# Engine orders from new step durations, two plans of tiles moved behind the row maxima, mean squares of batches 1 to 3 on GpSimd

## The chip, the cores and the metric

The kernel runs on one core of one Trainium2 chip. The metric is the device time of one execution in microseconds (us); the median of several runs is compared. Engines are named as the profile names them: PE is TensorE, DVE is VectorE, ACT is ScalarE, POOL is GpSimd, SP is the queue engine that issues most DMAs.

## The reference

The input x has 4 batches of 512 rows of 256 numbers. Four layers follow one another, each added to its input after a layer norm: an attention, a mixture of experts, a linear memory, and the same mixture of experts again.

```python
x = x + attn_a(layernorm(x), ...)
x = x + ffn(layernorm(x), Wr, Wg, Wu, Wd)
x = x + attn_b(layernorm(x), ...)
x = x + ffn(layernorm(x), Wr, Wg, Wu, Wd)
```

The attention has 16 query heads in 4 groups (one key and value head for each), a head size of 16, float16 projections with a bias, an RMS norm of each query and key head (`x * rsqrt(mean(x*x) + 1e-6) * scale`), rotary embedding, and a causal softmax:

```python
logits = einsum('btgrh,bsgh->bgrts', qg, k) * head_scale
probs = softmax(where(causal, logits, min), axis=-1).astype(float16)
out = einsum('bgrts,bsgh->btgrh', probs, v)
```

The mixture of experts sends each row to the 2 of 8 experts with the largest router values, weights them by a softmax over these, and computes `silu(x Wg) * (x Wu)` times `Wd` with a hidden size of 176. The memory layer has 16 heads and 4 banks of 16 by 16 memories; `elu(q) + 1` is multiplied with each, normalized, and the banks are mixed by a softmax.

## The kernel before

Everything a core does is first listed as steps on the host, put in an order for each engine, and then written out as one instruction stream for each engine. Class `Work` (line 81) does this. `add` (line 94) registers a step: its engine, a rank (a due time; smaller goes first), its planned duration, the steps that must have finished (`after`), those that must have been issued (`behind`), what its DMA takes to land (`lands`), the PSUM banks that it may fill (`banks`) and the step that empties its bank again (`emptied`). `order` (line 108) then plays the program forward in planned time: it takes the step that can start first, looks at all steps of the same engine that can start within `PATIENCE` times that step's duration, and issues the one of lowest rank. `HOP` is the planned time for a signal from one engine to another. The result is a fixed order for each engine (`ORDER`) and a PSUM bank for each matmul step (`PLACE`). On the chip every engine follows its order and waits by semaphores, so a step that waits holds all that stand behind it on its engine.

The attention works on units: one of 4 batches, one of 4 groups, and one of 11 pieces of a group's heads and row tiles (`UNITS`, line 75), 44 units a batch. For a unit, `first` (lines 896 and 898) puts scores into a bank, VectorE takes the row maxima (line 1327), and after all 11 units of a group `shift` (lines 1338 and 1339) writes the negative maxima into the queries. `shiftedT` (line 905) turns these, and `second` (lines 919 and 921) computes the transposed scores again, now shifted; ScalarE takes the exponential (line 1176), and `values` (line 934) multiplies with the values. `normalize` (lines 1348 and 1349) divides.

The front of a batch (function `front`) runs beside the units of the batch before: layer norm, projections (`qkv`), and then, for batches 1 to 3, on GpSimd `sines`, `cosines`, `rotate`, `keys` and `queries`; for batch 0 VectorE does most of it. The mean squares of the heads (lines 1298 and 1299) are on VectorE for all four batches: one reduction of 1280 squares to 80 sums, and one scaling. ScalarE turns them into inverse roots, and keys and queries need these. SP then copies the turned keys into a block layout by 4 DMAs for a group (`place_keys`, line 784).

Behind a batch's units come `back` (output projection), `norm` and `route`: the router, the choice of two experts, and 8 scatters of rows into the experts' regions, issued by GpSimd (line 1691). For batches 0 to 2 all matmuls of `front`, `back`, `norm` and `route` share PSUM bank 7.

The rows of a region are worked through in tiles of 128 rows, 39 tiles in three stages: tiles 0 to 8 need the scatters of batches 0 and 1, tiles 9 to 16 those of batch 2 as well, the rest those of batch 3. For each stage `release` adds a `count` matmul (line 1002) and a plan in 4 parts on VectorE (3 in the last stage; lines 1438 to 1514), some twenty small operations that write each tile's expert and rows. SP then loads tiles (line 814) into 8 buffers; each tile is turned (line 1010), multiplied by gate and up weights (line 1029), by way of ScalarE and VectorE (lines 1537 and 1541) turned again (line 1038), multiplied down (line 1046) and scattered back by GpSimd (line 1706).

Ranks of the first layers go by units: `unit(u)` is 1.25 u, and `tail` is 220.

Of the kernel before, what the change touches and what calls it, by code (L numbers as in the profile page):

```python
# [7 lines left out]
ALU = mybir.AluOpType  # L8
# [74 lines left out]
class Work:  # L83
# [5 lines left out]
    HOP, PATIENCE = 0.2, 0.2  # L89
# [4 lines left out]
    def add(self, engine, rank, time, kind, *a, after=(), behind=(), lands=0.0, banks=(), emptied=None):  # L94
        self.steps[engine, kind, *a] = (rank, time, tuple(after), tuple(behind), lands, banks, emptied)
# [12 lines left out]
    def order(self):  # L108
# [11 lines left out]
        while ready:  # L120
# [57 lines left out]
def rotates(b):  # L178

    return POOL if b else DVE  # L180


def front(w, b, ranks):
# [3 lines left out]
    for h in range(2):  # L187
        w.add(DVE, r(), 1.3, "f_stats", b, h, after=[(SP, "load_x")] + ([(POOL, "f_pow", b - 1), (DVE, "queries", 0)] if b else []))
    w.add(POOL, r(), 1.1, "f_pow", b, after=[(DVE, "f_stats", b, 0), (DVE, "f_stats", b, 1)]
          + [(ACTE, "f_apply", b - 1, NT - 1)] * (b > 0))  # L190
    w.add(DVE, r(), 0.2, "f_scale", b, after=[(POOL, "f_pow", b)] + [(ACTE, "f_apply", b - 1, NT - 1)] * (b > 0))
    for i in range(NT):
        w.add(ACTE, r(), 0.6, "f_apply", b, i, after=[(DVE, "f_scale", b)] + [(PE, "f_turn", b - 1)] * (b > 0)
              + [(ACTE, "f_apply", b, i - 1)] * (i > 0))
    w.add(PE, r(), 0.5, "f_turn", b, after=[(ACTE, "f_apply", b, NT - 1), (DVE, "constants")],
          banks=m, emptied=(ACTE, "f_turn", b))
    w.add(ACTE, r(), 1.05, "f_turn", b, after=[(PE, "f_turn", b)] + [(PE, "qkv", b - 1, NT - 1)] * (b > 0))
    for i in range(NT):
        w.add(PE, r(), 0.5, "qkv", b, i, after=[(ACTE, "f_turn", b), (ACTE, "constants"), (ACTE, "bias"), (POOL, "presets")]
              + [(PE, "qkv", b, i - 1)] * (i > 0), banks=m, emptied=(ACTE, "qkv", b, i))  # L200
        w.add(ACTE, r(), 0.66, "qkv", b, i, after=[(PE, "qkv", b, i)] + [(ACTE, "qkv", b, i - 1)] * (i > 0)
# [5 lines left out]
    w.add(POOL, r(), 3.2, "sines", b, after=made + [(POOL, "constants")] + last)  # L207
    w.add(e, r(), (3.0, 1.7)[b == 0], "cosines", b, after=made + [(POOL, "constants")] + last)
# [3 lines left out]
    w.add(e, r(), (3.0, 1.5)[b == 0], "rotate", b, after=[(POOL, "sines", b), (e, "cosines", b)])  # L212
    w.add(POOL, r(), 0.3, "clear", b, after=old + [(POOL, "presets"), (DVE, "presets")])
    w.add(e, r(), (0.7, 0.45)[b == 0], "keys", b, after=[(ACTE, "inv_rms", b), (e, "rotate", b), (POOL, "presets")]
          + [(PE, "keysT", b - 1)] * (b > 0))
    w.add(PE, r(), 0.25, "keysT", b, after=[(e, "keys", b)], banks=m, emptied=(ACTE, "keysT", b))
    w.add(ACTE, r(), 0.6, "keysT", b, after=[(PE, "keysT", b)]
          + [(SP, "place_keys", b - 2, g) for g in range(NG) if b >= 2])
    for g in range(NG):
        w.add(SP, r(), 0.9 if b == g == 0 else 1.8, "place_keys", b, g, after=[(ACTE, "keysT", b)] + [(PE, "second", b - 1, g, NU - 1)] * (b > 0),  # L220
              behind=[(SP, "place_keys", b, g - 1)] * (g > 0), lands=1.8)
    w.add(e, r(), (2.4, 1.25)[b == 0], "queries", b, after=[(ACTE, "inv_rms", b), (e, "rotate", b), (e, "keys", b),
# [3 lines left out]
    for n in range(2):  # L226
# [3 lines left out]
        w.add(ACTE, r(), 1.05, "queriesT", b, n, after=[(PE, "queriesT", b, n)]  # L230
# [3 lines left out]
def scores(w, b, unit):  # L234

    for g in range(NG):
        for n, (i, r0, nr) in enumerate(UNITS):
# [4 lines left out]
            w.add(PE, early, 0.21 * columns + 0.06 * nr, "first", b, g, n,  # L242
# [1543 lines left out]
```

## Time and profile before

| | |
|---|---|
| median of 3 runs | 614.28 us (613.52 to 617.08) |
| the profiled execution | 611.46 us |
| its span, first to last instruction | 609.7 us |
| mean granted TensorE clock | 0.918 |
| PE busy | 515.3 us, 85% of the span |
| DVE busy | 381.6 us, 63% |
| ACT busy | 273.5 us, 45% |
| POOL busy | 233.1 us, 38% |

The profile is of one execution. Start times count from the first instruction. The first units begin near 30 us, the last maxima of the attention end near 230, the first mixture of experts runs until about 340, the memory layer until about 480, and the second mixture of experts until the end. The granted clock is given as a share of 2.4 GHz; a stretch of 0.5 is one at 1.2 GHz. Matmuls are pipelined, so that the shown time of one includes some of its neighbour's.

### The profile page before, as it was taken

To read this page: it belongs to the slowest core of one execution; us is meant where nothing else is said; L and a number is where in the kernel's file an instruction comes from. 1 tells how busy PE (TensorE), PEld (TensorE's weight loads), DVE (VectorE), ACT (ScalarE), POOL (GpSimd) and SP (SyncE) were. 2 spreads that over 40 slices of the span, in tenths; PEclk is the share of its full clock that TensorE was granted. 3 is DMA by queue.
4 is the path that set the end of the run, shared out by engine and by line. 5 is a ranking of instruction groups with operands and counts; after the bars stand their busy time and mean duration, and the time that the engine had idled before them with its cause. 6 is when DMAs were issued, how large, how long until landed. Compare 5 with 4: busy or idle time off the path is not lost.

```text
span 609.7 us, 10879 instructions
## 1 busy us (share of the span) xinstructions
PE 515.3 (85%) x3399; PEld 343.7 (56%) x3399; DVE 381.6 (63%) x1096; ACT 273.5 (45%) x625; POOL 233.1 (38%) x249
## 2 busy tenths in 40 slices
PE   7798989888968959969999797999976987999970
PEld 4445545545635626746777554567735765677640
DVE  3799998658859783573444635777667564344462
ACT  3567977656836638522343430742321431334310
POOL 5406043335050050354434265257264445233320
PEclk9999998968979969988999998999969897899975
DMA  9860000200122110244333383310132235233673
GB/s 336 347 156 13 17 10 32 76 27 16 48 79 79 38 69 1 92 127 157 105 105 114 105 162 61 69 45 27 53 118 85 75 120 179 91 100 113 183 242 120
DMA packets 43591, 60.83 MB, mean 100 GB/s; under 512 B 5648, under 2 KB 38096, under 8 KB 42768
## 3 DMA queue, kind: packets, MB, share of 16 engines
q1 hardware_dynamic: 33552, 38.30, 20.2%
q0 software_dynamic: 9984, 21.83, 11.8%
q8 instruction: 29, 0.48, 0.3%
q14 instruction: 26, 0.21, 0.1%
HBM read 28.89 MB, written 25.00 MB: 88 GB/s over the span
## 4 chain that ended last, share of the span: by engine, by line
PE 45%; issue 8%; DVE 5%; DMA 5%; POOL 2%; another core or an unknown queue 2%; ACT 1%; SPq 0%; POOLq 0%; ACTq 0%; DVEq 0%
PE PS L1029 13%; PE PS L1046 9%; PE PS L1075 4%; DMA ys<-yo,xin 3%; PE PS L1010 3%; PE PS L1084 3%; PE PS L1092 2%; PE PS L1038 2%; PE PS L978 2%; PE PS L919 2%; PE PS L967 1%; DMA xin<-xs 1%; POOL xall L1700 1%; PE PS L896 1%
## 5 line engine op out<-in xcount | busy, mean ns | idle before, releaser
L1706 POOL DMA_INDIRECT ys<-yo,xin x78 | 75.6, 969 | 140.4 <-DVE yo L1550 134.4
L1327 DVE TENSOR_REDUCE smax<-PS 128x1 f32<-128x512 f32 (+3 forms) x176 | 104.2, 635 | 20.9 <-PE PS L898 11.8
L1029 PE MATMUL PS<-wexp,xTt 128*128 x312 | 113.3, 489 | 1.3 <-ACT xTt L1214 0.8
L1176 ACT ACTIVATE prob<-PS 128x512 f16<-128x512 f32 (+1 forms) x176 | 92.6, 559 | 33.7 <-PE PS L921 26.1
L1691 POOL DMA_INDIRECT xs<-xn,pos x64 | 63.1, 986 | 74.4 <-DVE pos L1424 57.2
L1046 PE MATMUL PS<-wexp,hT 88*128 x312 | 84.7, 397 | 2.3 <-ACT hT L1226 2.3
L1537 DVE SCALAR_TENSOR_TENSOR sg<-th,PS 128x176 f32<-128x176 f32 x78 | 26.2, 336 | 89.5 <-ACT th L1220 73.2
L919 PE MATMUL PS<-qT,kbd 128*128 128x512 f16 (+3 forms) x256 | 67.4, 320 | 5.6 <-ACT prob L1176 2.9
L896 PE MATMUL PS<-kbd,qT 128*128 128x512 f16 (+1 forms) x176 | 63.5, 377 | 8.2 <-DVE smax L1327 5.6
L1029 PEld LDWEIGHTS PS<-wexp,xTt 128*128 128x128 f32 x312 | 57.5, 203 | 21.8 <-issue 5.5
L1046 PEld LDWEIGHTS PS<-wexp,hT 88*128 88x128 f32 x312 | 57.9, 197 | 16.3 <-issue 5.0
L1220 ACT ACTIVATE th<-PS 128x176 f32<-128x176 f32 x78 | 24.7, 317 | 75.7 <-PE PS L1029 61.0
L1226 ACT ACTIVATE hT<-PS 88x256 f32<-88x256 f32 x78 | 29.5, 379 | 51.1 <-PE PS L1038 35.6
L1550 DVE TENSOR_SCALAR yo<-PS,xin 128x256 f32<-128x256 f32 x78 | 37.3, 481 | 23.2 <-PE PS L1046 16.5
L934 PEld LDWEIGHTS PS<-vaug,prob 128*128 128x128 f16 x640 | 36.0, 99 | 26.8 <-issue 11.5
L934 PE MATMUL PS<-vaug,prob 128*128 128x17 f16 x640 | 42.5, 173 | 7.6 <-issue 5.4
L1038 PE MATMUL PS<-first_rows,hf 128*88 128x128 f32 x156 | 32.1, 290 | 19.5 <-DVE hf L1541 14.1
L921 PE MATMUL PS<-ident_b,mask_b 128*128 128x128 bf16 (+2 forms) x176 | 45.0, 255 | 0.0
L898 PE MATMUL PS<-mask_b,ident_b 128*128 128x128 bf16 (+2 forms) x176 | 44.0, 250 | 0.0
L1075 PE MATMUL PS<-late_rows,qT 128*128 128x512 f32 x64 | 36.2, 667 | 6.8 <-DVE qa L1576 6.0
L1214 ACT ACTIVATE xTt<-PS 128x256 f32<-128x256 f32 x78 | 28.8, 379 | 28.8 <-PE PS L1010 28.0
L1038 PEld LDWEIGHTS PS<-first_rows,hf 128*88 128x88 f32 x156 | 19.3, 130 | 36.2 <-DVE hf L1541 16.4
(199 smaller groups left out, 843.3 us busy)
## 6 DMA issues: line engine op xcount, KB each, us to landing
xin<-xs SPq DMA_DIRECT2D x78, 129.0 KB
kbd<-ys SPq DMA_DIRECT2D x10, 512.0 KB
wexp<-in_experts SPq DMA_DIRECT2D x4, 1216.0 KB, 18.4
xs<-zeros SPq DMA_DIRECT2D x32, 129.0 KB
xn<-xn SPq DMA_DIRECT2D x8, 512.0 KB, 3.6
xall<-ys POOLq DMA_DIRECT2D x6, 512.0 KB, 6.0
xall<-in_x SPq DMA_DIRECT2D x4, 512.0 KB, 7.5
out<-xall SPq DMA_DIRECT2D x4, 512.0 KB
```

The lines of the kernel that those rows point to most:

```text
L896: pe.matmul(o, qT1[:, b % 2, g, i * P:(i + 1) * P], kbd[:, g, r0:r0 + nr, 0:w], start=True, stop=False, skip_group_check=True)
L919: pe.matmul(o[:, k], kbd[:, g, r0 + k, j * P:(j + 1) * P], qT2[:, g % 2, j * P:S], start=(k == 0), stop=False, skip_group_check=True)
L921: pe.matmul(o[:, :, 0:P], mask_b[:], ident_b[:].unsqueeze(1).to_broadcast([P, nr, P]), start=False, stop=True, skip_group_check=True).then ...
L934: mm = pe.matmul(o[:, i, r0 + k], prob[:, u % NPR, k * w + (i - j) * P:k * w + (i - j + 1) * P], vaug[:, b, j, g], start=(n == 0 and k == ...
L1029: mm = pe.matmul(PS[:, bank, 0:2 * FI], xTt[:, j % NXT, kc * P:(kc + 1) * P], wexp[:, bass.ds(expert[f, j], 1), kc * 2 * FI:(kc + 1) * 2 * FI]
L1038: mm = pe.transpose(PS[0:FH, bank, c * P:(c + 1) * P], hf[:, j % 2, c * FH:(c + 1) * FH], ident_f)
L1046: mm = pe.matmul(PS[:, bank, 0:D], hT[:, j % 2, c * P:(c + 1) * P], wexp[0:FH, bass.ds(expert[f, j], 1), DOWN + c * D:DOWN + (c + 1) * D] ...
L1075: pe.matmul(PS[:, bank], sig[:, b % 2, kc, i * P:(i + 1) * P], late["mem"][:, kc], start=True, stop=True).then_inc(filled[bank], 1)
L1176: act.activation(prob[:, u % NPR, 0:nr * w], PS[:, bank, 0:nr * w], ACT.Exp, scale=ATT_SCALE)\
L1327: dve.tensor_reduce(smax[:, i, REP * g + r0:REP * g + r0 + nr], PS[:, bank, 0:nr * w].rearrange("p (r w) -> p r w", r=nr), AX.X, ALU.max). ...
L1691: pool.indirect_dma_start(xs[f], bass.IndirectOffsetOnAxis(pos[:, f, b, i, k:k + 1], axis=0), xn[:, b % 2, i, k], None).then_inc(scattered ...
L1706: pool.indirect_dma_start(ys[f], bass.IndirectOffsetOnAxis(xin[:, j % NXIN, D + 1:D + 2].bitcast(I32), axis=0), yo[:, j % NYO], None).then ...
```

## The change

Three things are changed. The planner's constants and nearly all planned durations get new values: `HOP` falls from 0.2 to 0.05 (0.25 towards GpSimd), each engine gets a `TAIL` by which a step's end comes later, and `PATIENCE` falls from 0.2 to 0.1. The ranks of the first two releases of the first mixture of experts (stages 0 and 1) become larger. And the mean squares of batches 1 to 3 go from VectorE to GpSimd, as three additions of halves in place, a fourth that writes the sums, and the scaling. No other step is added or removed, apart from the filler matmuls before 30 us (line 840), whose number the planner works out. The functions `front`, `scores`, `back`, `norm`, `route`, `release`, `tile`, `combine`, `memory` and `plan_work` have new numbers throughout; one or two lines of each kind stand here.

```diff
-    HOP, PATIENCE = 0.2, 0.2
+    HOP, PATIENCE = 0.05, 0.1
+    TAIL = {"PE": 0.16, "ACT": 0.1, "DVE": 0.09, "POOL": 0.04, "SP": 0.0}
+    SLOW_HOP = 0.25
...
-        self.steps[engine, kind, *a] = (rank, time, tuple(after), tuple(behind), lands, banks, emptied)
+        self.steps[engine, kind, *a] = (rank, time, tuple(after), tuple(behind), lands + self.TAIL[engine], banks, emptied)
...
-                    ready[u] = max([ends[p] + (self.HOP if p[0] != u[0] else 0.0) for p in self.steps[u][2]]
+                    hop = self.SLOW_HOP if u[0] == POOL else self.HOP
+                    ready[u] = max([ends[p] + (hop if p[0] != u[0] else 0.0) for p in self.steps[u][2]]
...
-    w.add(ACTE, r(), 1.3, "square", b, after=made + [(DVE, "mean_square", b - 1)] * (b > 0))
-    w.add(DVE, r(), 1.8, "mean_square", b, after=[(ACTE, "square", b)])
-    w.add(ACTE, r(), 0.6, "inv_rms", b, after=[(DVE, "mean_square", b)] + last)
+    w.add(ACTE, r(), 1.17, "square", b, after=made + [(rotates(b - 1), "mean_square", b - 1)] * (b > 0))
+    w.add(e, r(), (4.2, 1.7)[b == 0], "mean_square", b, after=[(ACTE, "square", b)])
+    w.add(ACTE, r(), 0.48, "inv_rms", b, after=[(e, "mean_square", b)] + last)
...
-            w.add(DVE, early, 0.16 + 0.54 * columns, "first", b, g, n, after=[(PE, "first", b, g, n)])
-            w.add(PE, late, 0.27 * columns, "second", b, g, n,
+            w.add(DVE, early, 0.08 + 0.52 * columns, "first", b, g, n, after=[(PE, "first", b, g, n)])
+            w.add(PE, late, 0.215 * columns + 0.057 * nr, "second", b, g, n,
...
-    for part, time in enumerate((1.6, 1.7 if n == LAST else 1.2, 1.7 if n == LAST else 1.2, 1.4)[:4 - (n == LAST)]):
+    for part, time in enumerate((1.4, 1.7 if n == LAST else 1.2, 1.7 if n == LAST else 1.2, 1.95)[:4 - (n == LAST)]):
...
-    w.add(PE, t(0), 1.28, "gate_up", f, j, after=[(ACTE, "xT", f, j), (SP, "load_late")] + follow(PE, "gate_up"),
+    w.add(PE, t(0), 1.19, "gate_up", f, j, after=[(ACTE, "xT", f, j), (SP, "load_late")] + follow(PE, "gate_up"),
...
-    release(w, 0, 0, unit(BU * (B - 1) + 8), M_BANKS)
-    release(w, 0, 1, unit(BU * (B - 1) + 28), M_BANKS)
+    release(w, 0, 0, unit(BU * B - 2), M_BANKS)
+    release(w, 0, 1, unit(BU * B + 2), M_BANKS)
     release(w, 0, 2, tail + 2, TAIL_BANKS)
...
+                    elif kind == "mean_square":
+                        (b,) = a
+                        pool.wait_ge(squared, b + 1)
+                        halves = sq[:].rearrange("p i h d -> p (i h) d")
+                        for n in (HD // 2, HD // 4, HD // 8):
+                            link(pool.tensor_tensor(halves[:, :, 0:n], halves[:, :, 0:n], halves[:, :, n:2 * n], ALU.add))
+                        link(pool.tensor_tensor(ms[:], halves[:, :, 0], halves[:, :, 1], ALU.add))
+                        pool.tensor_scalar(msv[:], ms[:], 1.0 / HD, RMS_EPS, ALU.mult, ALU.add).then_inc(ms_ready, 1)
```

## Rows read from the trace of the kernel before

**Rows 1.** The page, chain that ended last: share of the span by engine.
```profile
PE 45%; issue 8%; DVE 5%; DMA 5%; POOL 2%; another core or an unknown queue 2%; ACT 1%; SPq 0%; POOLq 0%; ACTq 0%; DVEq 0%
```

**Rows 2.** Busy time by stretch (columns in the first line).
```profile
core 0: us, PE busy (x) PEld busy (x) DVE busy (x) ACT busy (x) POOL busy (x), PEclk, DMA share, GB/s
...
30.00:80.00 50.00, 46.05 (x473) 26.63 (x472) 46.68 (x99) 38.61 (x78) 12.46 (x11) 1.00 0.23 60
...
222.00:227.00 5.00, 4.98 (x30) 2.46 (x29) 3.70 (x8) 2.67 (x5) 2.65 (x3) 0.52 0.29 106
...
286.00:333.00 47.00, 46.99 (x230) 35.38 (x229) 20.90 (x56) 18.70 (x58) 18.75 (x20) 1.00 0.36 108
```

**Rows 3.** TensorE's timeline: start, length, then in brackets idle time before and releaser.
```profile
50.28 0.40 PE L905 MATMUL PS<-ident_h,qa 128*128 128x128 f16 x4 [1.83 <-DVE qa L1339]
...
89.71 0.39 PE L896 MATMUL PS<-kbd,qT 128*128 128x512 f16 x1 [1.82 <-DVE smax L1327]
...
144.75 0.42 PE L919 MATMUL PS<-qT,kbd 128*128 128x384 f16 x1 [1.72 <-ACT prob L1176]
...
178.12 0.27 PE L934 MATMUL PS<-vaug,prob 128*128 128x17 f16 x4 [3.48 <-issue]
...
190.00 0.39 PE L896 MATMUL PS<-kbd,qT 128*128 128x512 f16 x1 [1.46 <-DVE smax L1327]
...
221.87 0.61 PE L905 MATMUL PS<-ident_h,qa 128*128 128x128 f16 x4 [5.71 <-issue]
...
272.36 0.66 PE L1038 MATMUL PS<-first_rows,hf 128*88 128x128 f32 x2 [5.17 <-DVE hf L1541]
```

**Rows 4.** VectorE's timeline: mean squares, one shift, the first maxima of batch 1.
```profile
45.50 1.48 DVE L1298 TENSOR_REDUCE ms<-sq 128x80 f32<-128x1280 f32 x1
47.01 0.34 DVE L1299 TENSOR_SCALAR msv<-ms 128x80 f32<-128x80 f32 x1
...
48.05 1.51 DVE L1338 TENSOR_SCALAR qa<-smax 128x16 f16<-128x16 f32 x1
...
65.79 1.88 DVE L1327 TENSOR_REDUCE smax<-PS 128x1 f32<-128x512 f32 x3
...
87.49 1.57 DVE L1299 TENSOR_SCALAR msv<-ms 128x80 f32<-128x80 f32 x1
...
141.44 2.28 DVE L1299 TENSOR_SCALAR msv<-ms 128x80 f32<-128x80 f32 x1
```

**Rows 5.** VectorE's timeline: first and last step of plan one, plan two, last shift.
```profile
184.47 0.15 DVE L1438 TENSOR_SCALAR pl_tmp<-PS 128x8 f32<-128x8 f32 x1
...
189.05 0.17 DVE L1506 TENSOR_TENSOR pl_hi<-pl_lo 128x7 f32<-128x7 f32 x1
...
215.57 0.16 DVE L1438 TENSOR_SCALAR pl_tmp<-PS 128x8 f32<-128x8 f32 x1
...
221.59 0.23 DVE L1339 SCALAR_TENSOR_TENSOR qa<-smax,qa 128x16 f16<-128x16 f32 x1
...
230.55 0.23 DVE L1339 SCALAR_TENSOR_TENSOR qa<-smax,qa 128x16 f16<-128x16 f32 x1
```

**Rows 6.** GpSimd's timeline, front of batch 1.
```profile
47.37 2.13 POOL L1647 TENSOR_TENSOR rota<-qk,rope 128x1024 f32<-128x1024 f16 x1
...
50.22 2.90 POOL L1650 TENSOR_TENSOR rota<-rota,rotb 128x1280 f32<-128x1280 f32 x1
```

**Rows 7.** SP's timeline: issue of keys of batch 1 and of the first tiles.
```profile
56.25 5.83 SPq L784 DMA_DIRECT2D kbd<-kT  x8
...
191.09 4.32 SPq L814 DMA_DIRECT2D xin<-xs  x8
```

**Rows 8.** DMA issues from 180 to 290: count, size of one, median us to landing.
```profile
kbd<-kT SPq DMA_DIRECT2D x4, 32.0 KB, 1.8
```

**Rows 9.** Timelines of GpSimd and ScalarE during the scatters of batch 1.
```profile
167.50 1.06 POOL L1691 DMA_INDIRECT xs<-xn,pos  x1 [13.96 <-DVE pos L1424]
...
177.47 0.60 ACT L1176 ACTIVATE prob<-PS 128x512 f16<-128x512 f32 x1 [3.70 <-remote]
```

**Rows 10.** Groups of instructions: count, busy us, mean ns of one, idle before.
```profile
L1176 ACT ACTIVATE prob<-PS 128x512 f16<-128x512 f32 (+1 forms) x176 | 92.6, 559 | 33.7 <-PE PS L921 26.1
```

More of the change, by code:

```diff
@@ L213, in front @@
-    w.add(POOL, r(), 0.3, "clear", b, after=old + [(POOL, "presets"), (DVE, "presets")])
-    w.add(e, r(), (0.7, 0.45)[b == 0], "keys", b, after=[(ACTE, "inv_rms", b), (e, "rotate", b), (POOL, "presets")]
+    w.add(POOL, r(), 4.2, "sines", b, after=made + [(POOL, "constants")] + last)
+    w.add(e, r(), (2.8, 2.4)[b == 0], "cosines", b, after=made + [(POOL, "constants")] + last)
+    w.add(ACTE, r(), 1.17, "square", b, after=made + [(rotates(b - 1), "mean_square", b - 1)] * (b > 0))
+    w.add(e, r(), (4.2, 1.7)[b == 0], "mean_square", b, after=[(ACTE, "square", b)])
@@ L215, in front @@
+    w.add(ACTE, r(), 0.48, "inv_rms", b, after=[(e, "mean_square", b)] + last)
+    w.add(e, r(), (2.9, 1.48)[b == 0], "rotate", b, after=[(POOL, "sines", b), (e, "cosines", b)])
+    w.add(POOL, r(), 0.15, "clear", b, after=old + [(POOL, "presets"), (DVE, "presets")])
+    w.add(e, r(), (0.6, 0.34)[b == 0], "keys", b, after=[(ACTE, "inv_rms", b), (e, "rotate", b), (POOL, "presets")]
           + [(PE, "keysT", b - 1)] * (b > 0))
-    w.add(PE, r(), 0.25, "keysT", b, after=[(e, "keys", b)], banks=m, emptied=(ACTE, "keysT", b))
@@ L217, in front @@
-    w.add(ACTE, r(), 0.6, "keysT", b, after=[(PE, "keysT", b)]
+    w.add(PE, r(), 0.23, "keysT", b, after=[(e, "keys", b)], banks=m, emptied=(ACTE, "keysT", b))
+    w.add(ACTE, r(), 0.5, "keysT", b, after=[(PE, "keysT", b)]
           + [(SP, "place_keys", b - 2, g) for g in range(NG) if b >= 2])
     for g in range(NG):
-        w.add(SP, r(), 0.9 if b == g == 0 else 1.8, "place_keys", b, g, after=[(ACTE, "keysT", b)] + [(PE, "second", b - 1, g, NU - 1)] * (b > 0),
+        w.add(SP, r(), 1.2 if b == g == 0 else 2.4, "place_keys", b, g, after=[(ACTE, "keysT", b)] + [(PE, "second", b - 1, g, NU - 1)] * (b > 0),
@@ L256, in scores @@
         t = unit(BU * b + NU * (g + 1) - 0.5)
-        w.add(DVE, t, 0.5, "shift", b, g, after=[(DVE, "first", b, g, n) for n in range(NU)])
+        w.add(DVE, t, 0.4, "shift", b, g, after=[(DVE, "first", b, g, n) for n in range(NU)])
         last = NG * b + g - 2
-        w.add(PE, t, 0.25, "shiftedT", b, g, after=[(DVE, "shift", b, g)]
+        w.add(PE, t, 0.23, "shiftedT", b, g, after=[(DVE, "shift", b, g)]
               + ([(PE, "second", *divmod(last, NG), NU - 1)] if last >= 0 else []),
               banks=S_BANKS, emptied=(ACTE, "shiftedT", b, g))
-        w.add(ACTE, t, 0.6, "shiftedT", b, g, after=[(PE, "shiftedT", b, g)])
-        w.add(DVE, unit(BU * b + NU * (g + 2) + LAG), 0.75, "normalize", b, g, after=[(PE, "values", b, g, NU - 1)]
+        w.add(ACTE, t, 0.5, "shiftedT", b, g, after=[(PE, "shiftedT", b, g)])
+        w.add(DVE, unit(BU * b + NU * (g + 2) + LAG), 0.65, "normalize", b, g, after=[(PE, "values", b, g, NU - 1)]
               + [(PE, "outT", b - 1)] * (b > 0 and g == 0))
@@ L297, in norm @@
                [(DVE, "mem_out", b, 2 * n), (DVE, "mem_out", b, 2 * n + 1)])[s]
-        w.add(DVE, r(), 1.3, "stats", s, b, n, after=src + ([(POOL, "pow", *last), (DVE, "scale", *last)] if last else []))
-    w.add(POOL, r(), 1.1, "pow", s, b, after=[(DVE, "stats", s, b, n) for n in range(2)]
+        w.add(DVE, r(), 1.15, "stats", s, b, n, after=src + ([(POOL, "pow", *last), (DVE, "scale", *last)] if last else []))
+    w.add(POOL, r(), 1.03, "pow", s, b, after=[(DVE, "stats", s, b, n) for n in range(2)]
           + ([(ACTE, "apply", *last, NT - 1)] if last else []))
-    w.add(DVE, r(), 0.2, "scale", s, b, after=[(POOL, "pow", s, b)] + ([(ACTE, "apply", *last, NT - 1)] if last else []))
+    w.add(DVE, r(), 0.1, "scale", s, b, after=[(POOL, "pow", s, b)] + ([(ACTE, "apply", *last, NT - 1)] if last else []))
     if s == 1:
@@ L376, in tile @@
+    w.add(PE, t(2), 0.87, "down", f, j, after=[(ACTE, "hidden", f, j)] + follow(PE, "down"), banks=banks["Y"],
           emptied=(DVE, "down", f, j))
-    w.add(DVE, t(2), 0.5, "down", f, j, after=[(PE, "down", f, j)]
+    w.add(DVE, t(2), 0.4, "down", f, j, after=[(PE, "down", f, j)]
           + ([(POOL, "down", *tile_before(f, j, NYO))] if j >= NYO or f else [(DVE, "banks")]))
-    w.add(POOL, t(2), 1.25, "down", f, j, after=[(DVE, "down", f, j)], behind=follow(POOL, "down"), lands=2.5)
+    w.add(POOL, t(2), 1.2, "down", f, j, after=[(DVE, "down", f, j)], behind=follow(POOL, "down"), lands=2.5)
@@ L399, in combine @@
     for h in range(2 * (n is not None)):
-        w.add(DVE, rank, 1.4, "join", f, b, h, after=[(SP, "fetch", f, b, k) for k in range(2)],
+        w.add(DVE, rank, 1.34, "join", f, b, h, after=[(SP, "fetch", f, b, k) for k in range(2)],
               behind=[(DVE, "join", f, b, 0)] * h)
```

104 lines of the change are left out of this document (50 added, 54 removed).

## The prediction

> **What bounds the kernel now.** I read the chain of waits first: TensorE carries 45% of it and "issue" 8%, so the end is set by TensorE and by the holes in its work [rows 1]. Then the busy time by stretch. In the expert tiles TensorE is full, 46.99 of 47 us, with VectorE at 20.90 [rows 2]: nothing that reorders work can shorten that stretch. In the attention VectorE is as full, 46.68 of 50 us, beside a TensorE at 46.05 [rows 2]: the row maxima (line 1327) sit between the two score matmuls of every unit, so whatever else VectorE does there pushes TensorE. The change acts in the attention, so I listed TensorE's holes [rows 3] and looked up on VectorE's timeline what it did in each. Five of the seven follow a piece that the change moves: 1.83 us up to 50.28 (a mean square, then a late shift), 1.82 up to 89.71 and 1.72 up to 144.75 (mean squares), 1.46 up to 190.00 (the first plan), 5.71 up to 221.87 (the second plan) [rows 3 to 5]. After some of these holes the granted clock falls to 1.2 GHz: from 222 to 227 it is 0.52, and the same four transposes (line 905) take 0.61 us instead of 0.40 [rows 2, 3].
>
> **Sum and medians.** The durations come from an execution of 611.46 us whose span is 609.7, so 1.8 us lie around it; the median of the three runs is 614.28. I work out a difference and take it from the median.
>
> **Part 1: mean squares of batches 1 to 3 from VectorE to GpSimd.** Removed from VectorE are three reductions of 1.48 us and the scalings behind them, 0.34, 1.57 and 2.28: 8.6 us [rows 4]. Not all of it is path: the TensorE holes behind them sum to 1.83 + 1.82 + 1.72 = 5.4 us [rows 3]. Added on GpSimd are four halving additions over 640, 320, 160 and 80 elements and a scaling of 80, each waiting for the one before. GpSimd adds 1280 elements in 2.90 us [rows 6], so 1280 at that rate make 2.9 us at least; five starts at an assumed 0.2 make 3.9, and the diff's own figure is 4.2. I take 4.0. It lies between sines and keys on GpSimd. The units of batch 1 begin at 65.8 and the last shift is over at 230.8 [rows 4, 5]: 55 us a batch, so batches 2 and 3 begin near 121 and 176, more than 25 us after their scalings at 87.5 and 141.4 [rows 4], and 4 us more on GpSimd are hidden. For batch 1 they hardly are. Its keys go out on SP from 56.25, eight sends in 5.83 us, so the first group's four are issued by 59.2 and land 1.8 us later, at 61 [rows 7, 8]; TensorE wants them at about 65. So 4 us of cover stand against 4.0 of delay and a batch that begins up to 1.8 earlier: cost 0 to 2. I take 5.0 us of gain for the part, the 5.4 of the holes less a little of that. Its ends are -1 (a loss: only the delay) and 8.6.
>
> Against this part speaks that the same scaling of 80 numbers took 0.34, 1.57 and 2.28 us, and a shift's first step 1.51; that one ends at 49.56, and the GpSimd pass beside it at 49.50 [rows 4, 6]. So some VectorE steps wait out a GpSimd pass. SBUF of the Trainium skill (Who interferes with whom) says that `tensor_reduce` never contends on trn2, while `tensor_scalar` and steps with two SBUF inputs do, for the other's whole instruction. By that the reductions that go were harmless and 12 us of GpSimd work that come are not: if each of the three batches' shifts met the longest new pass (1.5 us), the sum would be 4.5 us worse, 608.0 instead of 603.5. The rows agree about the scaling. My sum keeps 5.0, because the three scalings that go had themselves lost 3.2 us in this way (1.57 and 2.28 less twice 0.34) [rows 4].
>
> **Part 2: the first plan, from line 1438 on.** It holds VectorE from 184.47 to 189.22 with one maximum of 0.6 inside, so 4.1 us in a stretch of maxima; TensorE's hole is 1.46 [rows 3, 5]. Gain 2.0, ends 1.0 and 4.1. Its count matmul fills PSUM bank 7 until the plan's first part has read it, and outT of batch 2 needs that bank next; I cost this at nothing, since the plan takes any idle place on VectorE, and it is rival (d) if it doesn't.
>
> **Part 3: the second plan.** It begins at 215.57 and the group's shift, behind it, is over at 221.82; TensorE has nothing else [rows 5]. That is 5.71 us of hole, then from 222 to 226.6 half clock, 2.3 us of lost work [rows 2, 3]: upper end 8.0. The lower end comes from elsewhere. While the eight scatters of batch 1 run, from 167.50, TensorE and ScalarE wait for one another with no releaser in the view: ScalarE 3.70 us, TensorE 3.48 [rows 3, 9]. Batch 2's scatters follow the choice at 215 and so lie under this plan. If they do what batch 1's did, a hole of that size stays, and with the clock the part is worth 0.5. I take 6.5, near the upper end, since in the stretch from 222 to 227 TensorE is busy 4.98 of 5 us [rows 2] with half of those scatters still to come.
>
> **Part 4: what the moved plans cost where they land.** Ranks 217.5 and 222.5 put them at the end of the maxima (the last unit has 218.75). VectorE has little to do there, and the two plans (4.1 + 5.8 = 9.9 us) run beside the last eleven `second` units, which ScalarE paces at 0.56 us, 6.2 us in all [rows 10]. But the first tile now waits for plan (4.1), for SP's issue, 1.9 us after the plan's end (189.22 to 191.09), and for a transfer of 129 KB; 32 KB land in 1.8, and I put 2.3 [rows 5, 7, 8]. That is 8.3 us after the last maximum, where the loads stood ready some 35 us ahead. Less 6.2 of units it leaves 2.1, and 0.6 more because TensorE isn't full while ScalarE paces it: cost 2.7. Ends 0 (the plans find idle places on VectorE earlier) and 9.5 (all of the 8.3, and half a clock loss of 2.3). Batch 3's own steps on VectorE stand behind the plans at worst for one piece, 1.4 us, inside these ends.
>
> **Part 5: the planner's new durations and hops.** They reorder every queue. In full stretches that can give nothing [rows 2]. Elsewhere the ranks keep the worst holes: the last plan still goes ahead of tiles, as in the 5.17 us up to 272.36 [rows 3]. No row prices a new order; I take 0, and bound it by that hole with most of its clock loss, 7 us either way.
>
> **Sum.** -5.0 - 2.0 - 6.5 + 2.7 + 0 = -10.8. The profiled execution would take 600.7, and the median 614.3 - 10.8 = 603.5 us.
>
> **Rivals.**
> (a) The scatters' waits take the place of the second plan. For it: the holes of batch 1's burst [rows 3, 9]. Against it: the full 222 to 227 [rows 2]. Part 3 shrinks to 0.5: -4.8, so 609.5.
> (b) Slower: the first tile waits on the path. Place: between the last maximum and the first load. Price 9.5, if TensorE runs dry while VectorE plans and the clock falls. It decides once the attention gives back less than that: with parts 1 to 3 at 1, 1 and 0.5 the sum is +7.0, so 621. For it: a cover of 35 us is gone. Against it: it needs low ends in three parts at once.
> (c) The new order also closes holes behind the attention: -10.8 - 7, so 596.5.
> (d) The change doesn't do what it says: the planner leaves no engine idle beyond its patience, so plan pieces slip in among the maxima, or bank 7 holds batch 2's steps up until they do, and batch 1's keys come late. Parts 1 and 2 give 2, part 3 gives 1, part 4 costs 0: 611.3.
>
> **How the numbers follow.** Forecast 0.54 (its own range 598 to 609), (a) 0.17, (b) 0.08, (c) 0.12, (d) 0.09. What a measurement of this kernel can tell from no change is about 0.5%, 3.1 us: 611.2 to 617.4. Faster: the forecast, (c), four fifths of (a), 0.80. Same: the rest of (a) and most of (d), 0.13. Slower: nearly all of (b), 0.07. The range reaches from 592, below (c) by most of its uncertainty, to 613, which takes in (a) and (d) and leaves out (b).
>
> **What would show it.** Right: no mean square on VectorE after batch 0; no hole near 48, 88 or 143 that follows VectorE; the last shift some 13 us sooner, near 217; plans behind it; the first tile about 9 us after it. Wrong: holes of 3 us or more in the third burst of scatters (a); TensorE idle over 5 us with a fallen clock before the first tile (b); TensorE waiting for batch 1's keys; the span from the first tile to the end longer by over 5 us.

## The result, and the profile of the changed kernel

| | before | after |
|---|---|---|
| median, first sitting | 614.45 us (10 runs) | 601.99 us (597.18 to 604.71, 10 runs) |
| ratio, 95% interval | | 0.9793 (0.9749 to 0.9837) |
| the profiled execution, its span | 611.46, 609.7 us | 601.7, 599.9 us |
| mean granted TensorE clock | 0.918 | 0.938 |
| PE, DVE, POOL busy | 515.3, 381.6, 233.1 us | 511.4, 372.8, 242.5 us |
| the changed kernel in a second sitting | 614.12 us | 601.46 us, ratio 0.9800 (0.9751 to 0.9849) |

12.5 us sooner; 10.8 were forecast (603.5). The total came near. Under it, one term was sized far too large, one cost didn't come where it was put, and a gain of the new durations, if it is one, was not foreseen. A sitting is a group of runs taken together on one chip. Ratios are of fast runs alone, medians of all runs. Differences in us below are differences of ratios times 614.4, unless medians are named.

Where the time went is read best at the end of the attention, which isn't the last shift but the last probabilities that ScalarE makes. ScalarE's timeline, kernel before:

```profile
242.72 0.60 ACT L1176 ACTIVATE prob<-PS 128x512 f16<-128x512 f32 x1 [0.68 <-PE PS L921]
```

The same for the changed kernel (its lines are numbered 5 higher; behind the new step in GpSimd's part, 13 higher):

```profile
233.40 0.60 ACT L1181 ACTIVATE prob<-PS 128x512 f16<-128x512 f32 x1
```

At that point both kernels have multiplied three tiles of the first experts by the gate and up weights, and one of them by the down weights. So the attention gave 9.3 us. From there to the end of VectorE's last step it is 363.0 us before and 362.7 after: between these two executions nothing is given back and nothing is won behind the attention. The two lie 9.8 us apart (611.46 and 601.7), the medians 12.5; where the other 2.7 us go, these profiles do not show.

Counted by the matmuls started from 29 us on, the changed kernel is 2.0 us ahead at the 600th (95.5 against 97.5), 7.4 at the 1000th (139.7 against 147.2), 9.4 at the 1400th (185.2 against 194.6) and 9.9 at the 1800th (235.0 against 244.9). The mix of matmuls behind a count differs a little, but nearly all of the lead is there before the last shift.

The last shift came 18.1 us sooner (212.19 against 230.31), the first tile 19.7 (213.03 against 232.69). Half of that is lost again at once. From the first tile to the last probabilities both kernels run these three tiles and the `second` matmuls of the last eleven units (16 of line 919). Busy time in that stretch, before:

```profile
232.69:242.72 10.03, 10.03 (x87) 6.90 (x88) 2.58 (x8) 8.15 (x19) 0.00 (x0) 1.00 0.01 2
```

and after (columns as in [rows 2]):

```profile
213.03:233.40 20.37, 14.60 (x107) 9.16 (x108) 8.81 (x40) 9.71 (x21) 8.72 (x9) 0.83 0.19 67
```

It takes 10.3 us longer: TensorE is idle for 5.8, and busy for 4.6 more, with a clock of 0.83 and 20 more matmuls. GpSimd, at rest before, sends its third burst of scatters there. VectorE makes the second plan there too, and the first tile has to wait for it: line 1542 takes up at 217.74 what ScalarE had ready at 214.83, where the kernel before waits 0.03 us. The scatters and not the plan seem to cost most of it. From the second step of the last shift to the last probabilities it is 12.2 us before and 21.0 after; in the kernel with spaced scatters below, whose plan also begins right behind the last shift, it is 12.2 again.

The page's chain of waits, shares by engine, answers to [rows 1]:

```profile
PE 21%; DVE 3%; DMA 3%; issue 2%; another core or an unknown queue 2%; SPq 1%; ACT 0%; POOL 0%; POOLq 0%; DVEq 0%; ACTq 0%
```

It holds only a third of the span here, so it isn't compared further; the stretches are read instead.

TensorE's timeline, changed kernel, beside [rows 3]:

```profile
50.14 0.40 PE L910 MATMUL PS<-ident_h,qa 128*128 128x128 f16 x4 [1.16 <-DVE qa L1344]
...
94.04 0.34 PE L901 MATMUL PS<-kbd,qT 128*128 128x384 f16 x1 [1.59 <-DVE smax L1332]
...
143.87 0.34 PE L901 MATMUL PS<-kbd,qT 128*128 128x384 f16 x1 [1.20 <-DVE smax L1332]
...
180.33 0.61 PE L924 MATMUL PS<-qT,kbd 128*128 128x512 f16 x1 [4.33 <-issue]
...
213.03 1.45 PE L1034 MATMUL PS<-wexp,xTt 128*128 x4 [0.61 <-ACT xTt L1219]
...
224.94 0.34 PE L924 MATMUL PS<-qT,kbd 128*128 128x384 f16 x1 [1.61 <-issue]
...
227.84 0.50 PE L924 MATMUL PS<-qT,kbd 128*128 128x384 f16 x1 [2.44 <-ACT prob L1181]
...
272.98 1.97 PE L1051 MATMUL PS<-wexp,hT 88*128 x4 [4.96 <-ACT hT L1231]
```

The 5.71 us in front of a shift are gone, and so are the 1.46 of the first plan. Near 50, 94 and 144 holes remain, 4.0 us where there were 5.4. Two new ones stand at 225 and 228, with a fallen clock behind them. Busy time by stretch, changed kernel, beside [rows 2] (the second row is the stretch that now has the fallen clock):

```profile
core 0: us, PE busy (x) PEld busy (x) DVE busy (x) ACT busy (x) POOL busy (x), PEclk, DMA share, GB/s
30.00:80.00 50.00, 46.64 (x463) 26.20 (x464) 45.53 (x103) 38.36 (x80) 16.84 (x17) 0.97 0.23 56
225.00:232.00 7.00, 4.56 (x22) 2.82 (x23) 1.01 (x3) 2.22 (x6) 1.70 (x2) 0.52 0.19 60
286.00:333.00 47.00, 46.59 (x222) 34.65 (x222) 20.53 (x55) 17.50 (x55) 17.31 (x19) 1.00 0.40 120
```

VectorE's timeline, changed kernel, beside [rows 4, 5]: the second shift of batch 0, the first plan from its first to its last step, the last shift's second step, the positions of batch 2's rows, and the second plan:

```profile
48.11 1.32 DVE L1343 TENSOR_SCALAR qa<-smax 128x16 f16<-128x16 f32 x1
49.46 0.62 DVE L1344 SCALAR_TENSOR_TENSOR qa<-smax,qa 128x16 f16<-128x16 f32 x1
...
189.56 0.15 DVE L1443 TENSOR_SCALAR pl_tmp<-PS 128x8 f32<-128x8 f32 x1
...
190.98 1.16 DVE L1332 TENSOR_REDUCE smax<-PS 128x1 f32<-128x512 f32 x2
...
207.75 0.17 DVE L1511 TENSOR_TENSOR pl_hi<-pl_lo 128x7 f32<-128x7 f32 x1
...
212.42 0.23 DVE L1344 SCALAR_TENSOR_TENSOR qa<-smax,qa 128x16 f16<-128x16 f32 x1
...
215.39 0.17 DVE L1429 CAST pos<-posf 128x8 int32<-128x8 f32 x1
...
216.09 0.16 DVE L1443 TENSOR_SCALAR pl_tmp<-PS 128x8 f32<-128x8 f32 x1
...
223.04 0.17 DVE L1519 TENSOR_TENSOR pl_skip<-pl_lo,pl_hi 128x8 f32<-128x8 f32 x1
```

The first plan did not go behind the maxima. It starts 5.1 us later than before and is cut into pieces among them, up to 207.9. The second does stand behind the last shift. GpSimd's timeline, changed kernel, beside [rows 6]:

```profile
47.22 2.15 POOL L1652 TENSOR_TENSOR rota<-qk,rope 128x1024 f32<-128x1024 f16 x1
49.33 0.67 POOL L1653 TENSOR_TENSOR rota<-qk,rope 128x256 f32<-128x256 f16 x1
50.07 2.99 POOL L1661 TENSOR_TENSOR sq<-sq 128x640 f32<-128x640 f32 x3
53.15 0.32 POOL L1662 TENSOR_TENSOR ms<-sq 128x80 f32<-128x80 f32 x1
53.56 0.25 POOL L1663 TENSOR_SCALAR msv<-ms 128x80 f32<-128x80 f32 x1
...
57.64 0.62 POOL L1668 TENSOR_TENSOR ka<-rota,inv 128x256 f16<-128x256 f32 x1 [0.86 <-POOL rota L1655]
```

A mean square takes 3.7 us there, from 50.07 to 53.81, where 4.0 were assumed.

### The profile page after: what moved, and what is told of

Its sections match the earlier page's. It is cut to its first block and busy times, and to the rows that moved or that the text cites. A ratio compares the mean times of both kernels' runs of the same rounds, so it can differ in the third digit from the quotient of the medians.

```text
span 599.9 us, 10877 instructions
## 1 busy us (share of the span) xinstructions
PE 511.4 (85%) x3392; PEld 341.0 (57%) x3392; DVE 372.8 (62%) x1090; ACT 272.1 (45%) x625; POOL 242.5 (40%) x264
## 5 line engine op out<-in xcount | busy, mean ns | idle before, releaser
L1181 ACT ACTIVATE prob<-PS 128x512 f16<-128x512 f32 (+1 forms) x176 | 94.8, 564 | 39.6 <-PE PS L926 28.0
L901 PE MATMUL PS<-kbd,qT 128*128 128x512 f16 (+1 forms) x176 | 65.0, 380 | 13.2 <-DVE smax L1332 5.3
L924 PEld LDWEIGHTS PS<-qT,kbd 128*128 128x128 f16 x256 | 21.7, 99 | 29.1 <-issue 11.0
```

The source lines that it names most:

```text
L901: pe.matmul(o, qT1[:, b % 2, g, i * P:(i + 1) * P], kbd[:, g, r0:r0 + nr, 0:w], start=True, stop=False, skip_group_check=True)
L924: pe.matmul(o[:, k], kbd[:, g, r0 + k, j * P:(j + 1) * P], qT2[:, g % 2, j * P:S], start=(k == 0), stop=False, skip_group_check=True)
L1181: act.activation(prob[:, u % NPR, 0:nr * w], PS[:, bank, 0:nr * w], ACT.Exp, scale=ATT_SCALE)\
```

## The experiments: one part at a time on the kernel before

Each ratio is to runs of the kernel before on the same chip, between the runs of the experiment. The three of this section and the first with the ranks put back ran together.

**The mean squares alone.**

```diff
-    w.add(DVE, r(), 1.8, "mean_square", b, after=[(ACTE, "square", b)])
+    w.add(e, r(), (4.2, 1.8)[b == 0], "mean_square", b, after=[(ACTE, "square", b)])
```

(with GpSimd's steps from the change)

> The kernel before with one part of the change alone: the mean squares of batches 1 to 3 on GpSimd, planned at 4.2 us; ranks, durations and hops as before. VectorE theory (the attention is bound by VectorE, so what leaves it is gained): the three holes of 1.83, 1.82 and 1.72 us near 48, 88 and 143 go, about 5 us, so some 609.5 against 614.4. Order theory (the gain of the whole change is the planner's new order): within 2 us of the kernel before. A GpSimd theory (the pass on GpSimd holds up the shifts and the keys of batch 1): slower, 615 to 619.

610.33 us, ratio 0.9921 (0.9885 to 0.9957), 4.9 us less. The last probabilities come at 239.42 instead of 242.72, with the same three tiles done, so 3.3 of it are seen there in the profiled executions. The time is the VectorE theory's, and the order theory and the GpSimd theory fall. That theory's sign did not come, though. The holes near 48, 88 and 143 are gone, but two others that follow maxima, of 2.60 us up to 58.53 and 2.08 up to 149.08, stand in their stead. TensorE's idle time from 30 us to the last probabilities is 32.4 us instead of 33.1, its busy time 177.0 instead of 179.6. So it is shown that the step's leaving VectorE gains 4.9 us, and not through which waits.

**The second plan alone.**

```diff
-    release(w, 0, 1, unit(BU * (B - 1) + 28), M_BANKS)
+    release(w, 0, 1, unit(BU * B + 2), M_BANKS)
```

> The kernel before with the second release alone moved behind the maxima (rank of the unit count plus 2); the first release, the mean squares and all durations as before. VectorE theory: the hole of 5.71 us up to 221.87 goes and with it 0.8 of lost clock, 6.5 us in all, so 608. Burst theory (the waits during the eight scatters of batch 2 take the hole's place): holes of 2 us and more and a fallen clock stay between 215 and 232, gain 0.5 to 2.5, so 612 to 614.

615.10 us, ratio 0.9985 (0.9940 to 1.0031): 0.9 us, not to be told from nothing. The profiled execution is longer than that of the kernel before (span 617.2 us), so mainly order and waits are read from it. TensorE's and ScalarE's timelines:

```profile
223.92 0.34 PE L919 MATMUL PS<-qT,kbd 128*128 128x384 f16 x1 [0.93 <-ACT prob L1176]
...
226.79 0.34 PE L919 MATMUL PS<-qT,kbd 128*128 128x384 f16 x1 [2.08 <-issue]
...
226.25 0.49 ACT L1176 ACTIVATE prob<-PS 128x384 f16<-128x384 f32 x1 [2.38 <-remote]
```

The 5.71 us hole is gone: the shift is at 216.86, the plan at 230.04, behind the last shift. In its place stand holes of 0.93 and 2.08 that nothing on VectorE explains, in the second half of the eight scatters of batch 2 (216.45 to 226.34) and just behind it, and VectorE's maxima wait 2.28 and 2.30 us there without a named releaser. The last shift comes only 0.6 us sooner (229.94, not 230.55), and the first tile starts at 232.86, where it did at 232.69. The plan had been standing on a stretch that is half lost anyway. Its new place costs something as well: VectorE is at it until 236.2, and the second tile's matmuls come at 238.84 instead of 235.97. How the lost gain divides between the two was not measured.

**The planner's durations alone.**

```diff
-    HOP, PATIENCE = 0.2, 0.2
+    HOP, PATIENCE = 0.05, 0.1
...
-        w.add(DVE, r(), 1.3, "f_stats", b, h, after=[(SP, "load_x")] + ([(POOL, "f_pow", b - 1), (DVE, "queries", 0)] if b else []))
+        w.add(DVE, r(), 1.15, "f_stats", b, h, after=[(SP, "load_x")] + ([(POOL, "f_pow", b - 1), (DVE, "queries", 0)] if b else []))
```

(and all other durations, tails and hops of the change)

> The changed kernel's durations, hops and tails in the planner, with mean squares on VectorE and both ranks as before. VectorE theory: part 5 is worth nothing, 614 with 2 us either way. Order theory: the new order carries most of the gain, 602 to 606. Were the order's own worth a loss that the other parts pay for, 617 or more.

613.60 us, ratio 0.9992 (0.9943 to 1.0040). By themselves they are worth nothing that can be seen.

Both ranks on the kernel before were not tried.

## The experiments: parts of the change undone

**Both ranks put back.**

```diff
-    release(w, 0, 0, unit(BU * B - 2), M_BANKS)
-    release(w, 0, 1, unit(BU * B + 2), M_BANKS)
+    release(w, 0, 0, unit(BU * (B - 1) + 8), M_BANKS)
+    release(w, 0, 1, unit(BU * (B - 1) + 28), M_BANKS)
```

> The changed kernel with the two releases' ranks put back. VectorE theory: the second plan stands among the maxima of batch 3 again, so the hole before the last shift comes back: 602 plus 2.0 and 6.5 makes 610.5. Burst theory: the plan only covers waits that are there anyway, so 603 to 605. With the finding that the first plan moved by 5 us only, both expect little of the first rank.

607.17 us, ratio 0.9872 (0.9786 to 0.9957). Beside the mean squares alone (0.9921) the durations would be worth 3.0 us once VectorE is rid of them, though the two intervals overlap.

**The second plan's rank put back**, the first as in the change:

```diff
-    release(w, 0, 1, unit(BU * B + 2), M_BANKS)
+    release(w, 0, 1, unit(BU * (B - 1) + 28), M_BANKS)
```

> The changed kernel with the second release's rank put back among the maxima of batch 3, the first release as in the change. With both ranks put back 5.2 us were lost (607.2 against 602.0). VectorE theory, by which the 5.71 us hole behind the second plan is the larger part: 606 to 607 and a hole of some 5 us before the last shift. If the first plan carries it: 602 to 603.5. If each needs the other: 604 to 608 with the first tile late.

606.87 us, ratio 0.9897 (0.9845 to 0.9949). All three theories look for a cause, and there is none: with this rank the planner makes the very order that it makes with the other, instruction by instruction on each engine. So the second rank does nothing once the first is moved, and this is a third measurement of the changed kernel, 1% from the first. Its profiled execution agrees with the first one's up to the last probabilities (234.19 with three tiles done); the rest took 369.1 us there and 362.7 in the other, with the same instructions. Parts are therefore compared below with what ran beside them.

**The mean squares put back on VectorE**, beside it:

```diff
-    w.add(e, r(), (4.2, 1.7)[b == 0], "mean_square", b, after=[(ACTE, "square", b)])
+    w.add(DVE, r(), 1.7, "mean_square", b, after=[(ACTE, "square", b)])
```

> The changed kernel with the mean squares of batches 1 to 3 put back on VectorE, planned at 1.7 us. If the parts add up, what the mean squares alone gave to the kernel before (614.7 to 610.3) is lost again: 602.0 plus 4.4 makes 606 to 607. If the attention then has no room for them any more, now that the order is tighter, more is lost: 609 to 612. If the order hides them, 602 to 603.

611.13 us, ratio 0.9969 (0.9928 to 1.0010). Against the 0.9897 beside it that is 4.4 us, as expected if the parts add up; against the first sitting's 602 it would have been 9, as the second expectation had it, and the two intervals overlap a little. Its last shift, at 211.1, is no later than the changed kernel's (212.2), and its last probabilities stand level (233.46 and 233.40), but its fourth tile starts 3.1 us later (236.41, not 233.30): the last shift alone measures nothing.

**The changed kernel again, and the two ranks put back again**, side by side:

> The changed kernel once more, beside the next three. The kernel with the second release's rank put back turned out to issue the same instructions in the same order on every engine as the changed kernel, and yet took 606.9 where the changed kernel had taken 602.0 in another sitting. If these are two draws of one kernel: a ratio of 0.979 to 0.990, some 602 to 607, and what the two ranks are worth is read only from kernels that run side by side. If the first sitting's 0.979 stands: 602 with 1.5 us either way.

> The changed kernel with both releases' ranks put back, once more, now beside the changed kernel itself. VectorE theory by its parts 2 to 4: the ranks are worth 2.0 and 6.5 less 2.7, so 5 to 6 us above the changed kernel. Burst theory: the scatters' waits take the place of the second plan, as where the second rank alone was moved (0.9985 of the kernel before): 0 to 2 us above the changed kernel.

601.46 us, ratio 0.9800 (0.9751 to 0.9849), and 605.90 us, ratio 0.9872 (0.9821 to 0.9922). The ranks are worth 4.4 us here, though these two intervals overlap as well. That is nearer the 5 to 6 of the VectorE theory than the 0 to 2 of the burst theory. Both kernels gave their first sitting's ratio again within 0.001, so 0.98 is the better figure for the change, and 0.9897 shows how far a sitting can stand off. The second plan's own rank does nothing here, so the 4.4 hang on the first one's. With it put back, the first plan writes its rows (line 1476) at 173.9 instead of 196.4, and the second, which needs the first, at 210.0, ahead of the last shift at 224.8. But the hole of 5.71 us doesn't come back with it: the plan stands in four pieces among the maxima, from 206.92 to 214.46, and the holes are of 3.11 us up to 214.37 and of 2.23 up to 217.92, in and behind the burst of scatters (206.70 to 216.59). Through which waits the 4.4 us come was not isolated.

## The experiments: what the scatters do

The holes that took the second plan's place, and those at 180, 225 and 228 in the changed kernel, lie in bursts of eight scatters on GpSimd (line 1704). GpSimd's and ScalarE's timelines, changed kernel, two of the bursts:

```profile
120.41 1.21 POOL L1704 DMA_INDIRECT xs<-xn,pos  x1 [8.26 <-DVE pos L1429]
...
129.53 0.96 POOL L1704 DMA_INDIRECT xs<-xn,pos  x1 [0.30 <-issue]
...
131.96 1.09 ACT L1181 ACTIVATE prob<-PS 128x512 f16<-128x512 f32 x2 [4.44 <-remote]
...
179.68 0.60 ACT L1173 ACTIVATE qT<-PS 128x512 f16<-128x512 f16 x1 [6.02 <-remote]
```

**Scatters doubled.** Each one of batches 0 to 2 is sent a second time, to a buffer that nothing reads.

```diff
+                        if f == 0 and b < B - 1:
+                            pool.indirect_dma_start(xd, bass.IndirectOffsetOnAxis(pos[:, f, b, i, k:k + 1], axis=0),
+                                                    xn[:, b % 2, i, k], None).then_inc(scattered[b % 2], 16)
```

> The changed kernel with each scatter of batches 0 to 2 of the first routing sent twice, the second time to a buffer in memory that nothing reads, so that the bursts are of 16 and last 20 us. Burst theory: the holes in the bursts, 12 us in all in the changed kernel, grow to 20 us or more, and with the clock 610 to 618. If those holes have nothing to do with the scatters: 602 to 604, the holes as long as they are.

**Scatters spaced.** Ten small chained writes on GpSimd behind each.

```diff
+                        if f == 0 and b < B - 1:
+                            for _ in range(10):
+                                link(pool.memset(mhalf[:, NT:], -0.5))
```

> The changed kernel with ten small chained GpSimd writes of a scratch part of a tile behind each scatter of batches 0 to 2 of the first routing, so that the scatters stand 2.5 to 4 us apart instead of 1.27; the planner is told 2 us more for each. Burst theory (what holds up TensorE and ScalarE is the density of eight scatters in 10 us): the holes of 3.6, 4.3 and 4.1 us that lie in or behind the three bursts of the changed kernel and the half clock after them go, 592 to 597. Price-for-each theory (each scatter delays what it delays, wherever it stands): holes of the same sum, spread over a longer stretch, 601 to 604. If the later landing of the rows holds up the loads of the first tiles: slower than 604.

The doubled bursts took 650.06 us, ratio 1.0586 (1.0433 to 1.0739): 43 us more than the 606.87 beside it, where 8 to 16 were expected. The spaced ones took 598.96 us, ratio 0.9804 (0.9648 to 0.9961), between the 592 to 597 of the burst theory and the 601 to 604 of price-for-each. Busy time from 118 to 146 us, the same 28 us of the first burst, in three kernels: the changed one, the doubled and the spaced.

```profile
core 0: us, PE busy (x) PEld busy (x) DVE busy (x) ACT busy (x) POOL busy (x), PEclk, DMA share, GB/s
118.00:146.00 28.00, 22.33 (x217) 12.45 (x214) 21.49 (x49) 15.46 (x30) 20.06 (x20) 0.88 0.14 47
```

```profile
118.00:146.00 28.00, 13.71 (x121) 7.05 (x120) 11.66 (x29) 9.46 (x19) 21.09 (x22) 0.71 0.24 84
```

```profile
118.00:146.00 28.00, 27.63 (x319) 17.04 (x316) 26.70 (x64) 22.97 (x45) 20.84 (x87) 1.00 0.14 47
```

In these 28 us TensorE does 217 matmuls where the scatters are sent every 1.27 us, 121 where the burst is twice as long, and 319 where the same scatters stand about 3.5 us apart. VectorE and ScalarE go with it, and so does the clock. The bytes are the same in the first and the third (47 GB/s), and GpSimd is as busy. ScalarE in the doubled burst:

```profile
134.00 0.60 ACT L1182 ACTIVATE prob<-PS 128x512 f16<-128x512 f32 x1 [5.88 <-remote]
143.35 1.09 ACT L1182 ACTIVATE prob<-PS 128x512 f16<-128x512 f32 x2 [8.75 <-remote]
```

The longest such wait, of 12.98 us up to 214.83, is in the second doubled burst. In the spaced kernel there is none: through all three spaced bursts (118.84 to 146 and 181.67 to 237) neither TensorE, ScalarE nor VectorE has a wait of 1.2 us or more without a named releaser. ScalarE alone has five in and just behind the changed kernel's three (1.23, 4.44, 6.02, 2.44 and 2.41). The planner was told of the longer steps, so the orders of the three kernels differ too; that these waits grow with a longer burst and go when it is spread out is what ties them to the density of the scatters. So the burst theory is shown for the waits, and price-for-each falls for them; the totals do not decide between the two. In the spaced kernel the last probabilities come at 225.73 with three tiles done, 7.7 us before the changed kernel's, but the rest took 367.8 us in its profile. Whether it beats the changed kernel stays open: it is 5.7 us below the kernel beside it that has the changed kernel's order (0.9897), level with the changed kernel's 0.9793 and 0.9800, and its interval holds all three. The fillers also cost something. GpSimd's front of batch 3 stands behind 27 us of scatters and fillers, and from 160 to 184 the spaced kernel's clock is 0.57:

```profile
160.00:184.00 24.00, 17.77 (x95) 9.65 (x95) 14.48 (x53) 5.99 (x10) 5.70 (x10) 0.57 0.16 50
```

**Spaced, the front of batch 3 first.**

```diff
-            w.add(POOL, r(), 1.27 + 2.0 * (f == 0 and b < B - 1), "scatter", f, b, i, k,
+            w.add(POOL, r() + 35 * (f == b == 0), 1.27 + 2.0 * (f == 0 and b < B - 1), "scatter", f, b, i, k,
```

> The kernel with spaced scatters, whose batch 0 scatters now give way to the rotation of batch 3's keys and queries on GpSimd, which stood behind 27 us of scatters and fillers there (holes of some 10 us between 157 and 183). Burst theory: the 11 us that the attention had gained by the end of the first burst now stay, the maxima of batch 3 are over near 200 to 205, and the whole takes 588 to 596. Price-for-each theory, by which spacing only moves the waits: within 3 us of the changed kernel. If later rows hold up the first tiles instead: no gain, TensorE empty before the first tile.

601.95 us, ratio 0.9779 (0.9731 to 0.9827), as the changed kernel beside it (601.46). The expected 588 to 596 missed, and the time is where price-for-each put it, though the waits without a releaser stay away from its spaced bursts too. GpSimd's timeline:

```profile
137.74 0.62 POOL L1668 TENSOR_TENSOR ka<-rota,inv 128x256 f16<-128x256 f32 x1
138.52 1.02 POOL L1704 DMA_INDIRECT xs<-xn,pos  x1 [0.16 <-issue]
...
162.48 1.93 POOL L1675 TENSOR_TENSOR qa<-rota,inv 128x1024 f16<-128x1024 f32 x1
```

The keys went ahead of the scatters, the queries did not: they come at 162.48, behind seven spaced scatters, where the changed kernel has them at 152.19. The shift of batch 3's first group is then at 185.7 against 174.4. A rank that puts the queries ahead as well was not tried.

**Spaced in both routings.**

```diff
-                        if f == 0 and b < B - 1:
+                        if b < B - 1:
```

> As the kernel before it, and the scatters of batches 0 to 2 of the second routing spaced in the same way. Burst theory: the holes in those bursts (2.5 and 2.3 us and the clock behind them in the changed kernel) go as well, 3 to 6 us less than the kernel before it. If GpSimd's fillers hold up the sums of the memory stage that stand behind them, it is no faster than that one, or slower by up to 5 us.

643.24 us, ratio 1.0495 (1.0440 to 1.0550), 41 us more than the kernel before it: the second theory in direction, eight times in size. TensorE's timeline:

```profile
416.10 2.07 PE L1089 MATMUL PS<-first_rows,qa 128*128 128x128 f32 x8 [12.12 <-POOL qa L1729]
...
471.87 2.07 PE L1089 MATMUL PS<-first_rows,qa 128*128 128x128 f32 x8 [14.49 <-POOL qa L1729]
```

In the memory stage TensorE waits for sums that GpSimd makes between its scatters.

## Why the prediction came near, and where it failed

**What bounds.** VectorE in the attention: its full 46.68 of 50 us were read from 30 to 80 alone, and there the changed kernel's VectorE is as full (45.53). Where the first two bursts of scatters go out it was not. The kernel before during the second burst, columns as in [rows 2]:

```profile
165.00:185.00 20.00, 13.77 (x139) 7.49 (x140) 11.56 (x31) 9.92 (x20) 7.80 (x8) 0.83 0.20 67
```

Neither TensorE nor VectorE is full in these 20 us. The prediction's sum left out that GpSimd's bursts bind there, though its part 3 names their waits. That work taken off VectorE shortens the attention is borne out by the 4.9 us of the mean squares, and the stretch behind neither gained nor lost between the two profiles (363.0 and 362.7).

**Part 1, mean squares, 5.0: right in size.** 4.9 alone and 4.4 inside the change; GpSimd's price was 3.7 for an assumed 4.0, and batch 1's keys, 4.4 us later (57.64, not 53.19), made no hole in TensorE. Its way of getting there was only half right. "No hole near 48, 88 or 143" failed: in the changed kernel three holes that follow VectorE still stand near 49, 93 and 143, 4.0 us where there were 5.4, and with the mean squares alone there are two, of 4.7. The one near 50 was not the mean square's alone. The shift's first step ends at 49.43 with GpSimd's pass of 49.37, its second, 0.62 instead of 0.23, at 50.08 with the next pass of 50.00. That is the rule from SBUF of the Trainium skill (Who interferes with whom), and here the trace agrees with it. Its price of 4.5 us for this change came in part. In batch 1 the new pass, 50.07 to 53.81, ran beside maxima, which are reductions, and these took 0.54 to 0.68 us as elsewhere. In batch 3 a shift's second step met the longest new addition (136.47 to 138.01) and took 1.60 us, until 138.09. All 32 steps of the shifts took 10.80 us where they had taken 9.55. Through which waits the 4.9 came was not isolated.

**Part 2, first plan, 2.0: the step failed.** It did not go behind the maxima; it slipped in among them 5 us later, in pieces, as rival (d) said of plan pieces. Between 181 and 213 TensorE has no hole of 0.7 us or more, so bank 7 held nothing up that can be seen. What this plan's move is worth by itself was not measured.

**Part 3, second plan, 6.5: the step that failed most.** Moved alone it gave 0.9 (at most 3.7 by its interval). The prediction took the upper end "since in the stretch from 222 to 227 TensorE is busy 4.98 of 5 us [rows 2] with half of those scatters still to come". But the eight went out from 215.35 to 225.26, so that by 222 six of them were issued, and the plan had lain over most of the stretch in which they hold the engines up. That is rival (a), and batch 1's burst [rows 9] had shown it; for the part alone the lower end of 0.5 was the right one. The changed kernel loses 10.3 of the 19.7 us by which the first tile came sooner in the stretch with this burst, with holes of 1.61 and 2.44 and a clock of 0.52 from 225 to 232. The sign named for (a), a hole of 3 us or more in the third burst, did not come in it. Nor did the rank move this plan: it stands behind the maxima because these end at 212 and batch 2's positions are ready only at 215.39.

**Part 4, landing, 2.7: did not come where it was put.** The first tile starts at 213.03, 0.8 us after the last shift began, not 9: the first plan, still among the maxima, had its rows out early, and SP issued the loads at 207.46. Rival (b) needed the first plan behind the maxima and had no ground. Something else landed instead: the second plan kept the first tile's product waiting for 2.9 us, beside the burst; in front of the second tile's matmuls (218.70) TensorE was idle for 0.36.

**Parts 2 to 4 together** were forecast at 5.8 us, and the two ranks measured 4.4. A term that was too large and a cost that did not come nearly cancel; the agreement is luck in that part. Nor is the 4.4 the hole of 5.71 that part 3 priced, since that did not return with the ranks.

**Part 5, durations, 0: right by itself** (0.5, from -2.5 to 3.5). With VectorE rid of the mean squares they seem to be worth some 3 us more, which the overlapping intervals do not show. That an order is worth more once an engine has room was not in the prediction, and rival (c) looked for it at the wrong place, behind the attention.

**Sum.** 4.9 for the mean squares, 3.0 for the durations on top and 4.4 for the ranks on top make 12.3, the 2.0% of the change; forecast 5.0, 0 and 5.8. These are differences along one row of ratios (1, 0.9921, 0.9872, 0.9800), so that they add up to the whole confirms nothing. Of the signs, no mean square is on VectorE after batch 0, as forecast; the last shift came at 212, not 217; and "the span from the first tile to the end longer by over 5 us" struck: it grew by 10.0 (373.0 to 383.0), all of it before the last probabilities.

## What to carry to other kernels

A hole that an engine's step seems to cause may only be covered by it: before pricing the step's removal, look at what else runs in that stretch, and at a like stretch without the step. Measure progress by a mark that has the same work behind it in both kernels (here the last probabilities, with three tiles done), since what is gained at an earlier mark can be lost before it counts. And where real work of GpSimd can stand between its indirect scatters, letting them stand apart is worth a trial, which was not made here; with fillers in one routing and batch 3's front first the time was level (601.95 and 601.46 us), and fillers in both cost 41 us, since TensorE then waits for GpSimd.

## What was not expected of the hardware

Eight indirect scatters of 128 rows, issued 1.27 us apart, slow TensorE, ScalarE and VectorE, mostly in the second half of the burst and a little beyond (TensorE busy for 22.33 of 28 us); sixteen leave TensorE 13.71 of 28; about 3.5 us apart they cost it nothing that can be seen (27.63 of 28). ScalarE's waits there name no releaser, up to 6.02 us with eight and 12.98 with sixteen. SBUF of the Trainium skill (Who interferes with whom) says that TensorE and ScalarE wait on nobody for its ports; both stop here, so by that rule the cause lies elsewhere. What it is, and from which distance on it stops, stays open.

The same instructions in the same order gave 0.979, 0.980 and 0.990 of the kernel before in three sittings. An interval from one sitting did not cover the next, so differences under 1% are told here only between kernels that ran side by side.
